# A fused decoder on one core: the next context's keys in blocks in the tail, next rows loaded early, context normalised in pieces behind the maxima

**Trace summary.** The page is one execution under the profiler, slowest core; times in us unless marked ns, Lnnn a source line. Parts: engine busy times, 40 slices in busy tenths (PEclk is TensorE's granted clock), DMA queues, the critical chain, the costliest instruction groups (busy, mean ns, idle before and its releaser), DMA issues. The chain is left out here.

```text
span 2226.1 us, 34663 instructions
## 1 busy us (share of the span) xinstructions
PE 1930.7 (87%) x12351; PEld 1129.6 (51%) x12351; DVE 1131.5 (51%) x2376; ACT 778.3 (35%) x1210; POOL 396.1 (18%) x404
## 2 busy tenths in 40 slices
PE   3579888989898989898989899988999957999995
PEld 2246335633563356345634563455356334867864
DVE  6624864485459545854585468446743631201111
ACT  0033453345334524352345234514442712032130
POOL 1003201310140024002400240033004010302303
PEclk8579998999999999999999899999999967999998
DMA  6503400340052016001600160015000003433314
GB/s 235 52 2 78 40 2 30 79 40 2 30 94 24 1 38 101 10 2 62 86 1 11 52 86 2 10 51 76 2 11 8 1 13 111 111 99 66 89 48 104
DMA packets 97317, 109.09 MB, mean 49 GB/s; under 512 B 9089, under 2 KB 91874, under 8 KB 97033
## 3 DMA queue, kind: packets, MB, share of 16 engines
q1 hardware_dynamic: 83136, 84.97, 19.0%
q0 software_dynamic: 9984, 12.77, 3.2%
q10 hardware_dynamic: 4048, 9.29, 1.2%
HBM read 70.85 MB, written 42.53 MB: 51 GB/s over the span
## 5 line engine op out<-in xcount | busy, mean ns | idle before, releaser
L602 ACT ACTIVATE pr_x<-psum,key_bias,k_inv 128x512 f32<-128x512 f32 x416 | 300.3, 774 | 343.7 <-PE psum L845 332.4
L1110 DVE TENSOR_TENSOR xn_x<-xn_x,pr_x 128x1024 f32<-128x1024 f32 x240 | 292.6, 1219 | 60.3 <-ACT pr_x L602 58.8
L845 PE MATMUL psum<-qT,xk 64*64 64x512 f32 x2176 | 301.2, 624 | 3.5 <-DVE sumT_x L1115 1.6
L857 PE MATMUL psum<-pr_x,xv 64*64 64x512 f32 x2176 | 285.8, 595 | 0.0
L992 DVE TENSOR_REDUCE nmax<-psum 128x1 f32<-128x512 f32 (+3 forms) x512 | 220.4, 484 | 65.3 <-PE psum L718 59.8
L586 ACT ACTIVATE pr_s<-psum 128x512 f32<-128x512 f32 x320 | 170.7, 608 | 183.0 <-PE psum L727 181.3
L715 PE MATMUL psum<-k_stack,q_stack 96*128 96x512 bf16 (+3 forms) x512 | 135.5, 325 | 39.0 <-DVE nmax L992 21.9
L1312 PE MATMUL psum<-xeT,w 128*128 128x384 f32 x512 | 167.4, 490 | 0.0
L478 POOL TENSOR_TENSOR inv_r<-var_r,minus_half 128x4 f32<-128x4 f32 x8 | 8.1, 1007 | 895.1 <-DVE var_r L968 895.1
L1324 PE MATMUL psum<-w,hT 128*128 128x256 f32 x768 | 166.4, 379 | 0.0
L857 PEld LDWEIGHTS psum<-pr_x,xv 64*64 64x64 f32 x2176 | 84.1, 135 | 148.1 <-issue 146.6
(11 more groups left out here) (219 smaller groups left out, 2733.2 us busy)
## 6 DMA issues: line engine op xcount, KB each, us to landing
w<-in_L_ffn_w SPq DMA_DIRECT2D x16, 1024.0 KB, 9.6
parts<-pr_s SPq DMA_DIRECT2D x48, 256.0 KB, 2.1
q_stack<-parts SPq DMA_DIRECT2D x48, 256.0 KB, 8.9
k_stack<-parts SPq DMA_DIRECT2D x48, 256.0 KB, 19.3
cb<-in_ctx SPq DMA_DIRECT2D x8, 1152.0 KB
xe<-expert_in SPq DMA_DIRECT2D x8, 792.0 KB, 6.3
expert_in<-xn_x ACTq DMA_DIRECT2D x12, 512.0 KB, 8.3
xs<-in_x SPq DMA_DIRECT2D x8, 512.0 KB, 3.6
```

Of the source, the lines that this page charges most:

```text
L602: nc.scalar.activation(pr_x[:, (2 * i + hh) % NPX, :], SX(k - 2 + hh), ACT.Exp, bias=bias, scale=k_inv[:, j * XH + h:j * XH + h + 1]).then ...
L845: mm(dst[to:to + XD, :], xk[lo:lo + XD, hp, j * P + to:j * P + to + XD], qT[lo:lo + XD, hp, :], start=True, stop=True, tile_position=(lo, to),
L857: mm(SUMS[rt][to:to + XD, :], xv[lo:lo + XD, j, 2 * hp + hh, :], pr_x[lo:lo + XD, (2 * i + hh) % NPX, :], start=j == 0, stop=j == KT - 1, ...
L1110: V.tensor_tensor(added, both_heads(i - 1) if j == 1 else added, both_heads(i), ALU.add).then_inc(tiles_added.sem, 1)
```

**Old kernel.**

- time, median of 3 runs: 2216.24 us (2216.22 to 2223.89)
- the profiled execution: its own time, its span: 2227.82 us, 2226.1 us
- mean granted TensorE clock of it: 0.933
- TensorE busy: 1930.7 us (87%)
- VectorE busy: 1131.5 us (51%)
- ScalarE busy: 778.3 us (35%)
- GpSimd busy: 396.1 us (18%)

**Task.**

```python
x = x + attn(layernorm(x))                    # causal, 16 heads of 16, float32
ln = layernorm(layernorm(x)); xn = layernorm(ctx) * g + b
q = ln @ Wq.T                                 # cross-attention: queries from x
k, v = split(concat([xn @ Wkv.T, ln @ Wlkv.T]))   # 1601 context keys, then 512 from x itself
out = softmax(where(mask, rms(q) * SCALE @ rms(k).T, -max)) @ v
x = x + out @ Wo.T + bo
logits = layernorm(x) @ w_router              # top 2 of 8, position by cumulative count, capacity 768
x = x + sum_k gate_k * expert[eidx_k](row)    # relu(row @ w1 + b1) @ w2 + b2
```

**Patch.** The context keys become eight blocks `sc_k` (two feature halves by four pieces of the context), made for the next element in the tail of the same round. `sc_stats`, `sc_norm` and `sc_T` are split into four pieces, with norm and transposes put behind the maxima. A new step `s_load` loads the next rows straight into `xn_s` at the head of the section, where they are normalised in place; `xs` is still loaded as before. The opening and the tail get an order written out by hand; four score units fewer run between the cross units (16 for 20). The computation of the slots leaves `r_places` and becomes `r_slots`, nearly last.

```diff
@@ steps
-    opening = [("l_stats", 0), ("c_k", 0), ("c_k", 1), ("l_norm", 0), ("x_base", 0), ("load", 0), ("l_T", 0), ("l_k", 0),
-             ("s_stats", 0), ("l_k", 1), ("l_sq", 0), ("s_norm", 0), ("l_q", 0), ("s_T", 0), ("s_q", 0), ("s_q", 1),
-             ("l_qss", 0), ("s_rest", 0), ("s_rest", 1), ("l_qn", 0)]
...
-    for u in range(-AHEAD, NXU):
-        if u + AHEAD < NXU:
-            put(u, "x_scores", u + AHEAD)
+    for k, step in enumerate(OPENING):
+        put(k - 100, *step)
+    for u in range(-AHEAD, NXU - AHEAD):
+        put(u, "x_scores", u + AHEAD)
         if u >= 0:
             put(u, "x_sums", u)
-    for k, name in enumerate(("sc_stats", "sc_norm", "sc_T")):
-        put(CONTEXT_AT + CONTEXT_PACE * k, name)
+    for k in range(PIECES):
+        put(STATS_AT + 0.7 * k, "sc_stats", k)
+        put(NORM_AT + 0.7 * k, "sc_norm", k)
+        for ch in range(C):
+            put(NORM_AT + 0.9 + 0.7 * k + 0.3 * ch, "sc_T", ch * PIECES + k)
+    put(KEYS_AT, "sc_k", 0)
...
-    for k, name in enumerate(("x_T", "x_out", "r_stats", "r_norm", "r_T", "r_logits", "r_best")):
-        put(NXU + 1 + TAIL_PACE * k, name)
-    put(PLACES_AT, "r_places")
-    for k, name in enumerate(("s_outT", "s_out")):
-        put(200 + k, name)
+    for k, step in enumerate(TAIL):
+        put(100 + k, *step)
...
-CONTEXT_AT, CONTEXT_PACE = 0.6, 1.5
-MAX_AT, MAX_PACE = 4.0, 0.42
-SCORES_AT, SCORES_PACE, SUMS_LAG = 23.5, 0.5, 0.8
-IN_CROSS, LATE_PACE = 20, 0.7
-HEAD_LAG, TAIL_PACE, PLACES_AT = 1.3, 2.2, 51.0
+STATS_AT, NORM_AT, KEYS_AT = 0.3, 19.5, 26.2
+MAX_AT, MAX_PACE = 3.5, 0.4
+SCORES_AT, SCORES_PACE, SUMS_LAG = 22.5, 0.5, 0.8
+IN_CROSS, HEAD_LAG = 16, 1.3
+OPENING = [("s_load",), ("s_stats",), ("l_stats",), ("c_v", 0), ("c_v", 1), ("c_v", 2), ("s_norm",), ("c_v", 3), ("s_T",),
+           ("l_norm",), ("c_v", 4), ("s_q", 0), ("x_base",), ("load",), ("l_T",), ("s_q", 1), ("l_k", 0), ("l_k", 1),
+           ("l_sq", 0), ("s_rest", 0), ("s_rest", 1), ("l_q",), ("c_v", 5), ("l_qss",), ("s_parts", 0), ("s_parts", 1),
+           ("l_v", 0), ("l_ss", 0), ("l_ss", 1), ("l_ss", 2), ("l_ss", 3), ("l_sq", 1), ("l_qn",), ("c_v", 6), ("l_v", 1),
+           ("l_qT",), ("l_ss", 4), ("l_ss", 5), ("l_ss", 6), ("l_ss", 7), ("s_v",)]
+units = lambda first, last: [("s_scores", i) for i in range(first, last + 1)]
+TAIL = [*units(16, 16), ("x_sums", 32), *units(17, 17), ("x_sums", 33), *units(18, 18), ("sc_k", 4), *units(19, 19),
+        ("x_head", 1), *units(20, 20), ("s_sums", 1), *units(21, 21), ("x_T",), ("s_head", 1), *units(22, 22), ("x_out",),
+        ("r_stats",), *units(23, 24), ("sc_k", 5), *units(25, 26), ("r_norm",), ("sc_k", 3), ("sc_k", 7), *units(27, 28),
+        ("r_T",), *units(29, 31), ("r_logits",), ("s_sums", 2), *units(32, 33), ("s_head", 2), ("r_best",), *units(34, 39),
+        ("sc_k", 2), ("s_sums", 3), ("r_places",), ("s_head", 3), ("sc_k", 1), ("s_outT",), ("sc_k", 6), ("r_slots",),
+        ("s_out",)]
@@ SyncE
+                    if name == "s_load":
+                        sp.dma_start(xn_s[:], a["x"][rows(sec.s), :, :].rearrange("a (t p) d -> p (a t) d", p=P)
+                                     ).then_inc(raw_in.sem, 16)
@@ TensorE
                     elif name == "sc_T":
-                        pe.wait_ge(normed["c"].sem, normed["c"].of(sec.s, 1))
-                        turned(cb, CT)
-                    elif name == "c_k":
-                        to_features(xwcT, i * P, cT, P, SCP, **to_act)
+                        ch, k = divmod(i, PIECES)
+                        pe.wait_ge(normed["c"].sem, normed["c"].of(sec.s, k + 1))
+                        dst = bank()
+                        for t in range(k * PART, min((k + 1) * PART, CT)):
+                            last = turn(dst[:, (t - k * PART) * P:(t - k * PART + 1) * P], cb[:, t, ch * P:(ch + 1) * P],
+                                        ident[:])
+                        last.then_inc(g_ready.sem, 1)
+                    elif name == "sc_k":
+                        ch, n = divmod(i, PIECES)
+                        whole("sc_T", PIECES + n)
+                        to_features(xwcT, ch * P, cT[:, :, n * S:min((n + 1) * S, SCP)], P, min(S, SCP - n * S), **to_act)
@@ VectorE
-                        dve.wait_ge(x_in.sem, x_in.of(sec.s, 16))
-                        variances("s", xs, 0)
+                        dve.wait_ge(raw_in.sem, raw_in.of(sec.s, 16))
+                        variances("s", xn_s, 0)
                     elif name == "s_norm":
-                        normalise("s", xn_s, xs)
+                        normalise("s", xn_s, xn_s)
...
-                        variances("c", cb[:, :, 0:DC], 2)
+                        variances("c", cb[:, :, 0:DC], 2, i)
                     elif name == "sc_norm":
-                        normalise("c", cb[:, :, 0:DC], cb[:, :, 0:DC])
+                        normalise("c", cb[:, :, 0:DC], cb[:, :, 0:DC], i)
...
-                        dve.wait_ge(g_taken.sem, g_taken.at(sec, g[0]))
+                    elif name == "r_slots":
+                        dve.wait_ge(g_taken.sem, g_taken.at(sec, TOOK[sec.kind]["r_places", 0]))
                         pl, kp, bs, f = (d2[x][:] for x in ("place", "keep", "base", "f"))
```

More of the change, by code:

```diff
@@ L89, in steps @@
     put(MAX_AT + NSU * MAX_PACE, "s_maxT")
-    scores_at = [SCORES_AT + i * SCORES_PACE if i < IN_CROSS else NXU + (i - IN_CROSS) * LATE_PACE for i in range(NSU)]
-    scores_at = [x + i // 10 * (SUMS_LAG + 0.2) for i, x in enumerate(scores_at)]
-    for i in range(NSU):
+    scores_at = [SCORES_AT + i * SCORES_PACE + i // 10 * (SUMS_LAG + 0.2) for i in range(IN_CROSS)]
+    for i in range(IN_CROSS):
         put(scores_at[i], "s_scores", i)
-    for k in range(H // HEADS_UP):
-        put(scores_at[10 * k + 9] + SUMS_LAG, "s_sums", k)
-        put(scores_at[10 * k + 9] + SUMS_LAG + HEAD_LAG, "s_head", k)
@@ L97, in steps @@
-    for hp in range(XH // 2):
-        put((hp + 1) * KT - 1 + HEAD_LAG, "x_head", hp)
-    for k, name in enumerate(("x_T", "x_out", "r_stats", "r_norm", "r_T", "r_logits", "r_best")):
-        put(NXU + 1 + TAIL_PACE * k, name)
-    put(PLACES_AT, "r_places")
-    for k, name in enumerate(("s_outT", "s_out")):
-        put(200 + k, name)
+    put(scores_at[9] + SUMS_LAG, "s_sums", 0)
+    put(scores_at[9] + SUMS_LAG + HEAD_LAG, "s_head", 0)
+    put(KT - 1 + HEAD_LAG, "x_head", 0)
+    for k, step in enumerate(TAIL):
+        put(100 + k, *step)
@@ L104, in steps @@
     order = sorted(plan, key=lambda x: x[0])
     return [(name, i) for _, name, i in order if ("s" if name[0] == "s" or name == "load" else "x") in STAGES[kind]]
-CONTEXT_AT, CONTEXT_PACE = 0.6, 1.5
-MAX_AT, MAX_PACE = 4.0, 0.42
-SCORES_AT, SCORES_PACE, SUMS_LAG = 23.5, 0.5, 0.8
-IN_CROSS, LATE_PACE = 20, 0.7
-HEAD_LAG, TAIL_PACE, PLACES_AT = 1.3, 2.2, 51.0
-PRODUCTS = {"l_T": C, "sc_T": C * -(-CT // 4), "l_q": T // 2, "s_T": C, "s_q": C, "s_v": T // 2, "l_qT": C,
+STATS_AT, NORM_AT, KEYS_AT = 0.3, 19.5, 26.2
@@ L115 @@
+PRODUCTS = {"l_T": C, "sc_T": 1, "l_q": T // 2, "s_T": C, "s_q": C, "s_v": T // 2, "l_qT": C,
             "s_max": 1, "s_maxT": 1, "x_T": C, "s_head": 1, "x_head": 2, "x_out": T // 2, "r_T": C, "r_logits": 1,
             "s_sums": 1, ("l_ss", 0): 1, ("l_ss", 4): 1, "r_places": 1, "s_outT": C, "s_out": T // 2}
-SCORES = {"x_scores": 2, "s_scores": 1, "c_k": -(-SCP // 512), "c_v": 1, "l_k": 1, "l_v": 1}
+SCORES = {"x_scores": 2, "s_scores": 1, "sc_k": 1, "c_v": 1, "l_k": 1, "l_v": 1}
 PIECES = 4
+PART = -(-CT // PIECES)
@@ L120 @@
 COL_TILES, ROW_TILES = 2, 2
-OFF_PE = ("load", "x_base", "s_stats", "s_norm", "s_rest", "s_parts", "sc_stats", "sc_norm",
+OFF_PE = ("load", "s_load", "r_slots", "x_base", "s_stats", "s_norm", "s_rest", "s_parts", "sc_stats", "sc_norm",
           "l_stats", "l_norm", "l_sq", "l_qss", "l_qn", "r_stats", "r_norm", "r_best")
@@ L318, in attention_and_routing @@
         C_ = lambda n, per, before=0: Count(sem(n), per, before)
-        x_in, c_in = C_("x_loaded", 16), C_("context_loaded", 32)
-        normed = {n: C_(f"normed_{n}", 1) for n in tiles_of}
+        x_in, raw_in, c_in = C_("x_loaded", 16), C_("x_to_norm_loaded", 16), C_("context_loaded", 32)
+        normed = {n: C_(f"normed_{n}", PIECES if n == "c" else 1) for n in tiles_of}
         padded = {n: C_(f"variance_padded_{n}", 1) for n in tiles_of}
@@ L387, in _ @@
                 for name, i in sec.steps:
-                    if name == "load":
+                    if name == "s_load":
+                        sp.dma_start(xn_s[:], a["x"][rows(sec.s), :, :].rearrange("a (t p) d -> p (a t) d", p=P)
+                                     ).then_inc(raw_in.sem, 16)
+                    elif name == "load":
                         if sec.kind == BOTH:
@@ L498, in _ @@
                         nc.gpsimd.tensor_tensor(i1, i1, inv2[:], ALU.mult).then_inc(powered["l"].sem, 1)
-                    elif name == "sc_norm":
```

(29 more changed lines are left out.)

**Forecast.** The prediction took TensorE to bound the kernel: 2.5 us before the maxima, 1.8 and 2.5 in the tail and zero in the opening make 6.8 us a round, 48 in seven, so 2168 us, range 2115 to 2208.

**After the run.** Slower: a run takes 3.9% more time than it did.

| | before | after |
|---|---|---|
| time, median | 2220.06 us (4 runs beside it) | 2307.34 us (2302.98 to 2308.49, 4 runs) |
| ratio | | 1.0386, 95% interval 1.0353 to 1.042 |
| profiled execution: its time, its span | 2227.82 us, 2226.1 us | 2307.28 us, 2305.5 us |
| mean granted clock | 0.933 | 0.902 |
| TensorE busy | 1930.7 us | 1981.4 us |

What follows compares the result with a forecast made beforehand.

Steps and rivals of the forecast that it cites:

- The opening costs nothing net: Opening: the 1.3 us wait for transposed rows goes, but statistics are reordered on VectorE and cover is shorter; counted zero.
- The sentence on the other side: Opening stops covering normalisations, transposes split cross pairs: 4 us a round; tail clock falls, filling wins 2; 2230 us, chance 0.05.
- The wait for the normalised context can be won, 2.5 us a round.: Stretch 886 to 896: waits for normalised context and its transposes' copies, 2.0 and 1.2 us, mostly vanish; 2.5 a round.
- The tail: half the idle time and half the clock back.: Tail, 796 to 816: key blocks and score units between routing steps win 1.8 us idle and 2.5 us clock a round.
- First and last section cancel.: First and last sections: the first gains key matmuls that the last sheds, netting nothing.

**Why the prediction was wrong.**

The prediction said 2168 us, 48 below before; the kernel took 2307.34, 87 above its 2220.06. **The main cause is GpSimd's queue in the opening of each round** (from the round's first matmul to its first cross unit). The change put two short jobs there behind long ones. The inverse deviations of the next rows (1.05 us) stood behind eight scatters of routed rows and the wait for their landing, which hold the queue from 615.4 to 628 in the round read here: the slots that the scatters need had been moved to nearly the end of the list. The query norms (2.9 us) stood behind the key norms, for whose operands GpSimd waited 4 us and on which it worked 5.8 us. TensorE then waited 5.4 and 7.7 us in that round, and its granted clock was 0.50 and 0.53 in the 20.7 us behind the waits. With only the query norms back ahead of the key norms the kernel took 2254.93 us, with only the slots computed early again 2252.86, and with both 2215.61: the whole loss of 87 us. A gain over the kernel before is hardly left (ratio 0.9982, interval 0.9964 to 0.9999).

The Trainium skill, "TensorE: Matmul & The Clock Gate", section "Architectural detail: the array is 16× 32×32, not 1× 128×128", says of the engines' queues: "GPSIMD is per-Q7 strict FIFO". The trace agrees: the query norms had their operands at 655.6 and began at 665.4, when the key norms ended.

The sum of the seven rounds, in us, in the two parts that the prediction priced (the forecast moves 7 x 12 us of key matmuls from the openings to the rest, and takes its 48 us off the rest):

| | before | forecast | the change | with both GpSimd orders restored |
|---|---|---|---|---|
| openings | 406 | 322 | 458 | 347 |
| rest of the rounds | 1106 | 1142 | 1122 | 1154 |

Point by point:

- *The opening costs nothing net* was the step that failed: 136 us over the forecast in seven rounds. The prediction weighed VectorE's order and TensorE's cover, and left out GpSimd, busy 18% of the span before. In the round read here the opening went from 57.5 to 66.9 us although 12 us of matmuls had left it. The sentence on the other side, a longer chain of normalisations that the opening no longer covers, had the right place; its 4 us a round were 21. Of its other parts, the clock did still fall in the tail, but the rest of the rounds took 20 us less than forecast, not more.
- *The wait for the normalised context can be won, 2.5 us a round.* That wait went, from 28.2 us in the run (13.8 of them in the seven rounds) to 0.7. There was room for it in the kernel before: the first maxima need the stacks (`q_stack`, `k_stack`), whose transfer kept the DMA engines full from 866 to 896 (below) and landed at 896.7, while the first maxima ran at 899.1; in the other rounds this gap was 2.8 to 6.4 us. But the room is no larger than that. In the changed kernel the long opening gave the stacks time to land, and TensorE did not wait for them in any round. With both GpSimd orders restored the stacks landed 64.5 us after the start of a round, where it had been 76.0, but TensorE came to its first maxima earlier still and waited 3.5 us a round for the stacks, a term that the prediction does not have. With the maxima begun later as well the kernel took 2200.3 us: 15 us of this could be had, by another change.

```profile
866.00:896.00 30.00, 25.24 (x178) 15.70 (x177) 18.34 (x56) 10.16 (x15) 14.78 (x7) 1.00 1.06 106
```

- *The tail: half the idle time and half the clock back.* The filling worked better than said, the clock did not come back. The last 44.7 us of a round before, and of one after, key blocks included:

```profile
776.00:820.70 44.70, 38.18 (x292) 26.99 (x291) 20.47 (x67) 11.42 (x23) 9.08 (x10) 0.89 0.10 34
```

```profile
802.10:846.80 44.70, 43.67 (x298) 28.59 (x295) 19.61 (x64) 13.20 (x27) 2.99 (x4) 0.89 0.09 29
```

  TensorE's idle time went from 6.5 to 1.0 us, and the clock is 0.89 in both.
- *First and last section cancel.* They did not: the first got 3 us longer, and the last, which lost the keys, 10.5 us. There TensorE waits 6.0 us for the scaled queries and 7.1 for the normalised rows, neither of which it waited for there before, with a clock of 0.77 (0.85 before).
- Where the forecast 48 us went with the GpSimd orders restored: 25 us in the openings and 12 in the rest, by the table. In the openings it is the granted clock: in one round 0.67 in 14.5 us at the end of the opening, worth 4.8 us. In the rest it is the waits for the stacks, 24.5 us, which alone are twice what is missing there. (Executions of the kernel before lie up to 13 us apart, so the 12 are no more than that.) Why the clock falls at the end of the opening is open. In the kernel before, the sums of the key squares ran in blocks of at most ten matmuls, and the clock of its opening was 1.00; the changed order runs them in two blocks of 34. Spreading them among other matmuls left the clock at 0.73, but also left a last block of 24, and so does not settle it.

**What to carry to other kernels.**

Where one list orders the work of all engines, read it once for each engine, the little-used ones too. Here, on an engine busy 18% of the time, a job of 1.05 us stopped TensorE for 5.4 us and one of 2.9 us for 7.7, because a longer job, or one still waiting for its operands, stood ahead of it. Before idle time is counted as a gain, look at what the next consumer needs and when that lands; here a transfer landed 2.4 to 6.4 us ahead of its consumer, and unless it lands earlier no more than that can be won in front of it. A stall of some microseconds on TensorE is to be charged with the lower clock behind it, here as much again (10.8 us idle, 9.9 of clock).

**What the hardware showed.**

On GpSimd a power of 128x4, 128x16 and 128x34 elements took 1.05, 2.9 and 5.8 us (1.0, up to 3.8 and up to 6.7 in the kernel before), and eight scatters of 128 rows, about 1.0 us each, held its queue for 12.5 us with the wait for their landing. The granted clock fell behind idle stretches (0.50 behind 5.4 us of idle, 0.53 behind 7.7), with which the Trainium skill agrees ("TensorE: Matmul & The Clock Gate", section "What's actually happening": the array is gated to half its clock when idle). With both GpSimd orders restored it also read 0.67 in a stretch in which TensorE was busy 14.0 of 14.5 us, behind and among 34 matmuls of two columns each; which of its work brings that on, the runs do not show.
